# An eight-core chain of twelve layers: another order of a stack's instructions, fewer fillers, expert weights loaded from the first block, tables loaded ahead

## The diff under test

**Entry.** SyncE issues the expert loads in the first block, behind `x` and the identity, and no longer waits there for either. `x` and the identity have a semaphore each (`entered`, `turned`), for which VectorE and TensorE wait in stage 0. The weights come in five parts of 1, 1, 2, 2 and 2 experts; three small tensors (`late`: the second bias, gamma, beta) follow the first part. ScalarE loads its first function table in the first block.

**Mixture of experts.** The wait for the small loads stands behind the transposes of the normalized tokens, not ahead of them. Fillers become 6, 2 and 2. In stages 9 and 11 ScalarE loads the silu table at the stage's start, and the routing's sigmoid comes from Tanh, which is in the same table, so that VectorE has two operations fewer there.

**The stack.** The bodies are written in another order on four engines, `refine` is split in four functions, and 9 fillers stand where 11 stood.

```diff
@@ enter
-            sp.dma_start(chip.ident[:, :], chip.dram["ident"]).then_inc(sig["entered"], 16)
-            sp.wait_ge(*sig("entered", 1))
+            sp.dma_start(chip.ident[:, :], chip.dram["ident"]).then_inc(sig["turned"], 16)
+            experts.load(sp)
...
+            nc.scalar.preload_act_table_set("exp_and_others")
@@ Experts
-LOADS = 4
+BOUNDS = (0, 1, 2, 4, 6, 8)
+LOADS = len(BOUNDS) - 1
...
-            e = slice(n * EXPERTS // LOADS, (n + 1) * EXPERTS // LOADS)
+            e = slice(BOUNDS[n], BOUNDS[n + 1])
...
+            if n == 0:
+                for name, tile in self.late:
+                    sp.dma_start(tile[:], dram[f"L{self.level}_{name}"]).then_inc(loaded["late"], 16)
@@ stage_moe, TensorE
             def bias(step):
+                pe.wait_ge(*loaded("late", 1))
...
-            warm(0 if gated else 12)
+            if angles:
+                pe.wait_ge(*chip.once("turned", 0))
+            warm(0 if gated else 6)
+            turn_normed(0)
+            warm(0 if gated else 2)
             pe.wait_ge(*loaded("loaded", 1))
-            turn_normed(0)
-            warm(0 if gated else 4)
             gate_logits(0)
-            warm(0 if gated else 4)
+            warm(0 if gated else 2)
@@ stage_moe, ScalarE
+                if gated:
+                    nc.scalar.activation(weights[:, :, 1:2], gap[:, :, :], ACT.Tanh, scale=0.5).then_inc(sig["exp_gap"], 1)
...
+            if gated:
+                nc.scalar.preload_act_table_set("silu_and_others")
+            copy_xT(0)
             act.wait_ge(*loaded("loaded", 1))
-            copy_xT(0)
@@ stage_moe, VectorE
             def finish_mix(step, out):
+                dve.wait_ge(*loaded("late", 1))
...
+            if angles:
+                dve.wait_ge(*chip.once("entered", 0))
             statistics(0)
@@ stack, TensorE
                     weigh(e, 0)
+                    weigh(e, 1)
                 fill_ffn(s, 2)
-                    weigh(e, 1)
                     turn_context(e, 0)
...
-                fill_team(3)
+                    project(u, 2)
                     to_tokens(e)
-                    project(u, 2)
                 fill_team(4)
-                    turn_normed(e)
                     turn_qk(u, 0)
+                    turn_normed(e)
+                fill_team(2)
                     up(e)
                     up_linear(e)
                     turn_qk(u, 1)
-                fill_team(1)
                     down(e)
@@ stack, ScalarE
                     copy_probsT(e, 0)
+                    copy_probsT(e, 1)
                     copy_raw(u, 1)
-                    copy_probsT(e, 1)
+                    squares(u, 1)
                     first_root(u, 0)
-                    squares(u, 1)
                     copy_ctxT(e, 0)
                     copy_ctxT(e, 1)
+                    copy_v(u)
                     first_root(u, 1)
                     ready_gelu(e)
-                    copy_v(u)
                     normed(e)
@@ stack, GpSimd
                     by_cos(u, 1)
+                    by_root(u, 0)
+                    root_squared(u, 0)
+                    corrected(u, 0)
                     refine(u, 0)
+                    by_root(u, 1)
                     deviation(e)
+                    root_squared(u, 1)
+                    corrected(u, 1)
                     refine(u, 1)
@@ stack, VectorE
                     norms(u, 1)
+                    sum_turns(u, 0)
                     by_sin(u, 1)
                     add_output(e)
-                    sum_turns(u, 0)
+                    scale(u, 0)
                     statistics(e)
-                    scale(u, 0)
                     normalize(e)
```

More of the change, by code:

```diff
@@ L99, in __init__ @@
         self.loop = Signals(nc, ctx, "loop", seeded=True, **dict.fromkeys(loop_names, 0))
-        self.once = Signals(nc, ctx, "once", **dict.fromkeys(["loaded", "fixed", "set", "reduced", "chain", "tables", "entered", "angled", "left"] + [f"experts{n}" for n in range(LOADS)], 0))
+        self.once = Signals(nc, ctx, "once", **dict.fromkeys(["loaded", "fixed", "set", "reduced", "chain", "tables", "entered", "turned", "late", "angled", "left"] + [f"experts{n}" for n in range(LOADS)], 0))
         self.layer = Signals(nc, ctx, "layer", **STACK_LAYER)
@@ L184, with enter @@
 PI_BELOW = 3.1415925
-def enter(chip):
+def enter(chip, experts):
     nc, sig = chip.nc, chip.once
-    sig.use(dict(set=1, entered=16 * 2))
+    sig.use(dict(set=1, entered=16, turned=16, **experts.loads()))
     with nc.Block() as block:
@@ L390, in moe_signals @@
     if gated:
-        per.update(silu=EXPERTS * chunks)
+        per.update(silu=EXPERTS * chunks, route_chain=8)
     else:
@@ L443, in stage_moe @@
     sig.use(moe_signals(gated, chunks))
-    loaded.use(dict(experts.loads(), **(Angles.LOADS if cossin is not None else {}), **(dict(left=16 * steps) if out is not None else {})))
+    loaded.use(dict(experts.loads(), **(dict(Angles.LOADS, entered=0, turned=0) if cossin is not None else {}), **(dict(left=16 * steps) if out is not None else {})))
     with ExitStack() as ctx:
@@ L527, in up @@
                 pe.wait_ge(*sig("xT", step, 1))
-                pe.wait_ge(*loaded(f"experts{e * LOADS // EXPERTS}", 1))
+                pe.wait_ge(*loaded(f"experts{next(n for n in range(LOADS) if e < BOUNDS[n + 1])}", 1))
                 for c in range(chunks):
@@ L2623, in body @@
                     ready_gelu(e)
-                if runs(u):
-                    copy_v(u)
-                if runs(e):
                     normed(e)
@@ L2652, in by_cos, with by_root @@
                 nc.gpsimd.tensor_tensor(to, heads, cos, ALU.mult).then_inc(att["by_cos"], 1)
-            def refine(step, n):
-                y, to = root[:, n, :], refined[:, n, :]
+            def by_root(step, n):
                 pool.wait_ge(*att("root", step, n + 1))
@@ L2863, in program @@
         chip.stack = Stack(chip, ctx)
-        enter(chip)
         for level in range(LEVELS):
```

45 lines of the change are left out of this document (25 added, 20 removed).

## What the kernel has to compute

```python
x = x + 0.5 * ffn(_layernorm(x), weights)
x = x + attn(_layernorm(x), weights)
x = x + 0.5 * ffn(_layernorm(x), weights)
```

## Where the time went without the edit

| what | value |
|---|---|
| three runs | 1032.48, 968.58, 979.9 us, median 979.9 |
| the profiled execution | 969.56 us, its slowest core (core 1) spans 967.5 |
| spans of cores 0 to 7 | 962.1, 967.5, 962.8, 956.0, 963.9, 953.5, 960.5, 951.8 us |
| busy on core 1 | PE 786.2 us (81%), DVE 553.7 (57%), ACT 469.7 (49%), POOL 250.9 (26%) |

### One profiled run, no edit

The page is one execution under the profiler, slowest core; times in us unless marked ns, Lnnn a source line. Parts: engine busy times, 40 slices in busy tenths (PEclk is TensorE's granted clock), DMA queues, the critical chain, the costliest instruction groups (busy, mean ns, idle before and its releaser), DMA issues. The chain is left out here.

```text
span 967.5 us, 26211 instructions; the slowest of 8 cores (951.8 to 967.5 us)
## 1 busy us (share of the span) xinstructions
PE 786.2 (81%) x10828; PEld 603.9 (62%) x10828; DVE 553.7 (57%) x1158; ACT 469.7 (49%) x769; POOL 250.9 (26%) x319
## 2 busy tenths in 40 slices
PE   6776966837999898999978659999998889859768
PEld 5664864714666675767667436666666666648647
DVE  1246232225777776777744446777776767735445
ACT  2323331233666665666642435666665656633342
POOL 0010002214344333343311043333343333300200
PEclk9899897957999999999997968999999999988879
DMA  6233001001142515151116110252524241112100
GB/s 179 68 108 136 1 1 40 3 0 45 41 137 61 156 41 155 41 156 42 46 41 183 59 32 23 55 160 54 155 71 126 60 136 47 41 47 85 35 1 6
DMA packets 35238, 69.47 MB, mean 72 GB/s; under 512 B 8488, under 2 KB 13360, under 8 KB 35120
## 3 DMA queue, kind: packets, MB, share of 16 engines
q1 hardware_dynamic: 35120, 67.80, 24.1%
HBM read 43.68 MB, written 0.13 MB: 45 GB/s over the span
## 5 line engine op out<-in xcount | busy, mean ns | idle before, releaser
L2652 POOL TENSOR_TENSOR stage_halves<-stage_raw,stack_tables 128x1024 f32<-128x1024 f32 x48 | 118.9, 2477 | 225.6 <-ACT stage_raw L2520 225.6
L2723 DVE TENSOR_REDUCE stage_norm<-stage_square 128x16 f32<-128x1024 f32 x48 | 58.0, 1209 | 21.9 <-ACT stage_square L2527 21.9
L2671 POOL TENSOR_TENSOR stage_rstd<-stage_var,minus_half 128x1 f32<-128x1 f32 x24 | 32.5, 1356 | 142.3 <-DVE stage_var L2764 142.3
L2733 DVE TENSOR_REDUCE stage_negmax<-stage_team 128x8 f32<-128x512 f32 x48 | 33.2, 691 | 61.0 <-PE stage_team L2363 61.0
L2343 PE MATMUL stage_wide<-ident,stage_qk 128*128 128x128 f32 x384 | 54.7, 289 | 14.3 <-DVE stage_qk L2695 11.9
L2695 DVE TENSOR_TENSOR stage_qk<-stage_qk,stage_rnorm 128x1024 f32<-128x1024 f32 x48 | 58.8, 1225 | 9.9 <-POOL stage_rnorm L2666 9.6
L2407 PEld LDWEIGHTS stage_team<-ident 128*128 128x128 f32 x416 | 55.9, 195 | 12.0 <-issue 12.0
L2707 DVE TENSOR_TENSOR stage_halves<-stage_raw,stack_tables 128x512 f32<-128x512 f32 x96 | 61.9, 686 | 0.3 <-issue 0.3
L2407 PE MATMUL stage_team<-ident 128*128 128x128 f32 x416 | 60.3, 278 | 0.5 <-issue 0.5
L2716 DVE TENSOR_TENSOR stage_qk<-stage_halves 128x1024 f32<-128x1024 f32 x48 | 58.6, 1220 | 0.7
L2343 PEld LDWEIGHTS stage_wide<-ident,stage_qk 128*128 128x128 f32 x384 | 44.8, 147 | 20.3 <-DVE stage_qk L2695 20.3
(11 more groups left out here) (312 smaller groups left out, 1656.1 us busy)
## 6 DMA issues: line engine op xcount, KB each, us to landing
stage_v_win<-stage_v SPq DMA_DIRECT2D x144, 130.0 KB, 2.4
stack_wq<-in_T_wq SPq DMA_DIRECT2D x12, 512.0 KB, 5.6
stack_wk<-in_T_wk SPq DMA_DIRECT2D x12, 512.0 KB, 7.0
stack_wv<-in_T_wv SPq DMA_DIRECT2D x12, 512.0 KB, 8.6
stack_wo<-in_T_wo SPq DMA_DIRECT2D x12, 512.0 KB, 8.7
stack_w<-in_T_w SPq DMA_DIRECT2D x12, 341.0 KB, 7.8
stage_v_win<-stage_v SPq DMA_DIRECT2D x48, 65.0 KB, 2.1
stack_w<-in_T_w SPq DMA_DIRECT2D x12, 192.0 KB, 7.4
```

The lines of the kernel that those rows point to most:

```text
L2652: nc.gpsimd.tensor_tensor(to, heads, cos, ALU.mult).then_inc(att["by_cos"], 1)
L2723: nc.vector.tensor_reduce(norm2[:, n, :], square[:, n, :].rearrange("p (h d) -> p h d", d=LD), AX.X, ALU.add)\
```

## Expected

No engine was full; waits between engines bound the 22 stack steps, about half the time. From 969.56 us, gains of 7.0, 0.7, 7.3, 2.0, 1.6 and 0.4 (19.0) gave 950.6; own range 942 to 956, whole range 941 to 966.

## Timing with the edit

Change in run time: -1.2%.

The changed kernel takes 958.69 us (median of 16 runs, 950.79 to 985.36), the kernel before 970.47 (16 runs). The ratio is 0.9878, with a 95% interval of 0.9852 to 0.9904: 1.2 per cent faster, within the 2 per cent that counted as no change. It lies inside the range given (941 to 966), but outside the forecast's own 942 to 956: 950.6 was 8 us too low.

The account below looks back on a forecast made before the run.

Parts of the forecast that it names:

- the walk: Stack step, waits followed back from TensorE through VectorE to GpSimd: 0.32 us gained a step, 0.17 to 0.39.
- power 0.54: GpSimd in a full stack step: the power for rstd takes 0.54 us, not 1.47, with VectorE idle.
- the second of the three operations behind the power: GpSimd's small operations for k: this one starts 0.08 us ahead of VectorE's addition; if caught, the step gains only 0.17.
- The case taken as the upper end (0.39): Stack step: the second small operation gets through, TensorE is free at 323.11, not 323.50; 8.6 us over 22 steps.
- VectorE's part: Stack step: 0.34 us saved before `sum_turns(u,0)`, statistics 0.76 late, power starting at 319.53.
- The stack's term: Stages 6 and 8: 22 steps at 0.32 us, 7.0 us, plus 0.7 in the draining steps.
- Two of eleven fillers a step go [...] worth nothing: TensorE in the stack: the fillers removed stand in waits, so by themselves they bring 0 us.
- Entry and stage 0: Earlier weights and angle tables bring 7.3 us, between 0 and 8.2; stage starts at 12 to 13, tables land at 25.2.
- Stages 2, 9 and 11: Mixture stages: transposes no longer held by fillers or small loads, table load moved; gains of 2.0, 1.6 and 0.4 us.
- The other half of the rule on ports: Stack: VectorE would wait for a GpSimd operation started first, up to 0.2 us a step, sum 955; left out.
- rivals B: Entry pays nothing, as SyncE holds all engines longer or weights come no sooner: 957.9 us, chance 0.10.
- E: Stack step keeps its length, by an unseen wait or the small operation caught: 957.6 us, chance 0.08.

Follow-up runs that it names:

- e6: e3 with the first small GpSimd operation for k behind the power again, as before: step 22.19 us against 21.90, profiled 955.16 us.
- e7: e3 with the two fillers between the two weighings again, as before: step 22.26 us against 21.90, profiled 958.35 us.
- e2: The changed kernel with the stack's order of before: 970.79 and 966.42 us, against 967.93 to 975.25 for the kernel before in the same job.
- e8: The kernel before with 9 small products more in a step, 41 and 10 more ahead of the stacks: ratio 0.9867 to before, profiled 961.84 us.
- e3: The changed kernel with 11 small products more in a step (769 TensorE instructions) and 12 ahead of the second stack: 933.95 and 931.21 us.
- e4: e3 with 38 small products ahead of the first stack and none ahead of the second, putting marks close together: profiled 979.48 us.

## Looking back

### Why the prediction held, and where it did not

- *The step.* The rows went as the walk had them: power 0.54, `scale` 1 without a wait, clock 1.00, the second of the three operations behind the power passing ahead of the addition. e6 and e7 show two parts of this by themselves (0.29 and 0.36 a step); the power's is seen in rows alone. The size was off: 0.53 a step and not 0.32, or 11.7 us and not 7.0. The case taken as the upper end (0.39) is what happened, and VectorE's part came 0.12 earlier than the walk had it: the power starts 16.15 us into the step and not 16.27.
- *What was left out.* The stack's term took for granted that TensorE runs when no engine holds it. The step that failed is "Two of eleven fillers a step go [...] worth nothing": eight instructions less a step, and 82 less ahead of the stack, moved the marks, and the stops rose by 7.6 us a core. The rows of the forecast don't count instructions, though stops of 0.7 to 4.0 us stood in the trace of before. In all, stages 6 and 8 are 4.6 and 3.8 us shorter. That is not 11.7 less 7.6: the first step of each stack, which ran under full clock on all cores before (23.95 and 24.86 us), takes 21.88 and 23.11 after, 2.8 more than 0.53 each. So 8.4 is near the 7.7 forecast by luck, as errors cancel.
- *Entry and stage 0.* Start at 13.0, angles at 25.6, no wait at the mixes, 7.5 us on core 1 (60.5 to 53.0), where 7.3 were worked out; the first product started at 18.47 and not at 17.5. Over the 8 cores it is 4.9, since core 1 had the longest stage 0 before.
- *Stages 2, 9 and 11.* 1.6, 1.8 and 0.2 measured, 2.0, 1.6 and 0.4 forecast.
- *The other half of the rule on ports.* By the page SBUF — State Buffer of the Trainium skill (Who interferes with whom) VectorE, too, would wait for a GpSimd operation that had started first, and the sum would have been 955. The second operation behind the power runs from 379.73 to 379.93, the addition starts at 379.82 and takes its usual 1.22: no such wait is seen.
- *The time.* The profiled executions differ by 18.5 us, the runs' medians by 11.8. The median, 958.69, stands next to the times of rivals B (957.9) and E (957.6), not to the forecast; the rows speak against both, as the angles came at 25.6 and the step is 0.53 shorter. The lower end of the forecast's own range doesn't follow from what it names: full gain of stack and entry is 1.6 and 0.9 us more, which gives 948 and not 942. e2 shows that the parts don't add up in a whole kernel: the 7 us that the entry and the mixtures gained were lost in the stacks, 3.8 of them in stops that the trace shows. Why the changed kernel's other runs took some 8 us more than the profiled one is open, as they have no trace; on the slowest core of most of them the granted clock was 0.886 to 0.905, and 0.914 in the profiled one.

### What to carry to other kernels

Count the instructions of a loop's body on a busy TensorE, not only their time: where dense stretches make it stop at some of the marks 256 instructions apart, a few small products that bring the body's count to a multiple of 256 (or one more, as here), put where the engine waits anyway, can hold the marks where they do no harm. In the stacks this gained 12.8 us on the kernel before (e8) and 19.9 on the changed one (e3), the reordering 8.4. It has to be the right place: the same products with the marks elsewhere cost 45.5 us over e3 (e4). An edit far ahead of a loop can cost time in it by shifting that count, so judge an edit by its own stage, then look at the stops of the others. Loads issued in a block that all engines leave together cost their issue time on every engine; put there only what the next block needs first.

### What the hardware showed that was not expected

All 122 stops of over 0.7 us in the steps of the two kernels stand ahead of an instruction whose number leaves 187 or 188 when divided by 256. They last up to 4.99 us, end 0.99 to 1.62 us behind the landing of a packet of 256 instructions, and all but vanish when the count is fixed with the marks apart (17.3 to 0.4 us). Two things come together in them. Of the steps of the two kernels in which three marks fall within 11.2 us, 74 of 78 stop when weights come in (over 100 GB/s in the step) and 46 of 97 when not; of 177 with the marks further apart none does. In the ten other kernels 56 steps stop with the marks 12.6 us apart or more, and in each of them weights come in, at 132 GB/s or more.
